# An 8-batch attention and routed-GELU kernel: first slots, last batch and last output re-ordered, one accumulation flag mended

**Profile.** One profiled execution on the slowest core, in us unless ns is written; L12 is line 12 of the kernel. 1 busy time (PEld: TensorE's weight loads), 2 busy tenths in 40 slices (PEclk: granted clock), 3 DMA queues, 4 the chain that ended last, 5 costly groups with the idle time before them and its releaser, 6 DMA issues.

```text
span 379.7 us, 7988 instructions
## 1 busy us (share of the span) xinstructions
PE 364.9 (96%) x2714; PEld 209.7 (55%) x2714; DVE 288.3 (76%) x887; ACT 313.7 (83%) x390; POOL 93.4 (25%) x88
## 2 busy tenths in 40 slices
PE   7999999999999999999999999999999999999882
PEld 7654444545554555545554555555554556766572
DVE  4964346689958897689958897689968894488987
ACT  3578988989889998889889998889889897889911
POOL 4010011012711073012711073012711071110235
PEclk9999999999999999999999999999999999999998
DMA  6479385795968685795768685795668296900001
GB/s 214 159 196 171 107 200 136 216 208 151 200 200 181 178 165 179 219 210 143 189 214 167 171 167 178 222 205 149 184 220 167 113 171 218 167 3 3 27 30 55
DMA packets 44056, 61.27 MB, mean 161 GB/s; under 512 B 15936, under 2 KB 29120, under 8 KB 44032
## 3 DMA queue, kind: packets, MB, share of 16 engines
q1 hardware_dynamic: 44032, 60.96, 63.7%
HBM read 36.83 MB, written 24.12 MB: 160 GB/s over the span
## 4 chain that ended last, share of the span: by engine, by line
PE 79%; DVE 12%; ACT 3%; issue 2%; DMA 2%; POOL 1%; SPq 1%; DVEq 0%; POOLq 0%
PE ps_m L513 28%; PE ps_o L643 25%; PE ps_s L620 18%; ACT pr L849 2%; PE ps_o L692 2%; PE ps_s L670 2%; PE ps_m L498 1%; PE ps_o L507 1%; DMA xn_b<-xn_blocks 1%; PE ps_m L597 1%; DVE higher L1325 1%; DVE split L1117 1%; DMA xn_blocks<-xn 1%; DVE xn_t L1094 1%; SPq L416 1%
## 5 line engine op out<-in xcount | busy, mean ns | idle before, releaser
L849 ACT ACTIVATE pr<-ps_s 128x1024 f32<-128x1024 f32 x256 | 248.8, 1030 | 32.5 <-PE ps_s L620 28.1
L643 PE MATMUL ps_o<-pr,v_x 128*32 128x512 f32 x896 | 107.7, 598 | 0.3 <-DVE v_in L1170 0.2
L620 PE MATMUL ps_s<-qk_st 48*128 48x512 f32 x448 | 84.3, 450 | 1.5 <-DVE qk_st L1128 0.8
L620 PEld LDWEIGHTS ps_s<-qk_st 48*128 48x128 f32 x448 | 36.6, 184 | 63.8 <-ACT pr L849 48.6
L1542 POOL TENSOR_TENSOR att_t<-att,att_t 128x512 fp32r<-128x512 f32 x14 | 18.0, 1287 | 142.3 <-ACT att_t L842 142.3
L643 PEld LDWEIGHTS ps_o<-pr,v_x 128*32 128x32 f32 x896 | 23.4, 109 | 50.0 <-issue 49.0
L1537 POOL TENSOR_TENSOR rstd<-ve,minus_half 128x4 f32<-128x4 f32 x14 | 16.6, 1182 | 103.6 <-DVE ve L997 103.6
L1100 DVE TENSOR_TENSOR split<-ps_m,split 128x512 fp32r<-128x512 f32 x32 | 22.0, 689 | 18.2 <-ACT split L835 18.2
L1142 DVE STREAM_TRANSPOSE o_x<-ps_o 128x512 f32<-128x512 f32 x28 | 20.1, 716 | 10.4 <-PE ps_o L643 10.4
L513 PE MATMUL ps_m<-wv,xn_t 128*128 128x256 f32 x192 | 26.9, 289 | 0.0
L513 PEld LDWEIGHTS ps_m<-wv,xn_t 128*128 128x128 f32 x192 | 23.6, 188 | 5.7 <-issue 5.7
(11 more groups left out here) (138 smaller groups left out, 502.0 us busy)
## 6 DMA issues: line engine op xcount, KB each, us to landing
qk_st<-qk_parts SPq DMA_DIRECT2D x62, 256.0 KB, 4.8
qk_parts<-split SPq DMA_DIRECT2D x28, 512.0 KB, 3.4
qk_st<-qk_parts SPq DMA_DIRECT2D x62, 128.0 KB, 5.7
out<-y_out SPq DMA_DIRECT2D x16, 256.0 KB, 3.0
x_in<-in_L_attn_x SPq DMA_DIRECT2D x7, 512.0 KB, 8.6
x<-in_L_attn_x SPq DMA_DIRECT2D x7, 512.0 KB, 3.8
xn_blocks<-xn SPq DMA_DIRECT2D x6, 512.0 KB, 2.6
xn_b<-xn_blocks SPq DMA_DIRECT2D x24, 128.0 KB, 3.3
```

The source lines that it names most:

```text
L620: mm = nc.tensor.matmul(ps_s[:, n % 2, tile * S:(tile + 1) * S], k_st[rows, pair, kc * P:(kc + 1) * P], q_st[rows, pair, :], start=True, s ...
L643: mm = nc.tensor.matmul(ps_o[j * VW:(j + 1) * VW, :], v_x[:, kc, GROUP * g + j, :], pr[:, p, kk, j, :], start=kc == 0, stop=kc == TC - 1)
L849: nc.scalar.activation(pr[:, r % 2, kk, 2 * pair:2 * pair + 2, :].rearrange("p j q -> p (j q)"), ps_s[:, n % 2, :], ACT.Sigmoid, scale=SCA ...
```

**Starting point.**

| | before |
|---|---|
| median of 3 runs | 381.25 us (381.16 to 382.58) |
| the profiled execution, its time | 381.53 us |
| its span in the trace | 379.7 us |
| PE busy | 364.9 us (96%) |
| ACT busy | 313.7 us (83%) |
| DVE busy | 288.3 us (76%) |
| POOL busy | 93.4 us (25%) |
| TensorE's granted clock, whole span | 0.996 |
| chain of waits, share by engine | PE 79%, DVE 12%, ACT 3%, issue 2%, DMA 2%, POOL 1%, SPq 1% |
| last 4.7 us (375.0 to 379.7) | DVE busy 2.11 us, PE, ACT idle |

**Reference program.**

```python
x = x + attn(layernorm(x))            # 16 heads of 16; weights sigmoid(q k^T * 0.25),
                                      # divided by (their sum over the keys + 1e-6); then Wo
def ffn(x):                           # B, L, D = 8, 512, 256
    k = int(L * 0.75)
    scores = einsum('bld,d->bl', x, w_router)
    _, top_idx = top_k(scores, k)
    selected = take_along_axis(x, top_idx)
    processed = gelu_tanh(einsum('bkd,de->bke', selected, w_block))
    return x.at[batch_idx, top_idx].set(processed)   # other rows pass through
x = x + ffn(layernorm(x))
```

**Patch.** At the start, `direct_slots` is spread between the low parts of the weights, in the order in which its inputs appear. In step `LAST`, batch 6's GELU goes from squares, gates and two VectorE products to a copy of h (`keep`) and, in the tail, four ScalarE activations (`late_gelu`); the copy of the score row and the low half of the attention go to VectorE; in quads 0, 3 and 7 the value sum is cut in two around a tile of scores; the two warm-ups of the step are gone. VectorE's list has layer norm 2 and the router of the last batch's first half inside the step, its statistics by `bn_aggr`, and the counts of `tail` in a new order. The base rows of chunks 0 and 1 are made by ScalarE (`half_affine`) instead of GpSimd; the last output goes in three requests. In `half_y` the accumulation of the two chunks in a bank begins once (`s == 0`), so that the first chunk's first half of the sum is kept.

```diff
-LAST_BANK = {("y", 0): 1, ("y", 1): 0, ("xt", 0): 2, ("xt", 1): 1, ("h", 0): 2, ("h", 1): 0}
+LAST_BANK = {("y", 0): 1, ("y", 1): 1, ("xt", 0): 2, ("xt", 1): 0, ("h", 0): 2, ("h", 1): 1}
-        WARM_TURN, WARM_NORM = 4, 15
-        WARM_LAST = {0: (4, 1, ("qk", LAST, 3)), 3: (4, 1, ("qk", LAST, 3))}
+        WARM_TURN, WARM_NORM = 3, 7
+                    if isinstance(b, int) and b == B:
+                        for n, own in enumerate((slice(0, 2), slice(2, 3), slice(3, 4))):
+                            sp.wait_ge(last_ready, n + 1)
+                            sp.dma_start(out_d[b - 1, :, own], y_out[:, own, :]).then_inc(turned, 16)
+                        return
             def half_y(i, pass_c):
...
-                                                  wo[:, r, c, :], start=c == 0 and n == 0,
+                                                  wo[:, r, c, :], start=c == 0 and s == 0 and n == 0,
             def half_h(i):
-                pe.wait_ge(half_taken["xt"], i + 1)
...
+                if i == 0:
+                    pe.wait_ge(half_taken["xt"], 1)
+                else:
+                    pe.wait_ge(half_xt_hi, 2)
+                for part in range(2):
+                    if part == 1:
+                        pe.wait_ge(half_taken["xt"], i + 1)
+                    passes = [(l, r) for l, r in PASSES if l == part]
...
             def last_step():
...
                     if r == 0:
                         weighted_sum(LAST - 1, QUADS - 1, 0, True)
+                        half_scores(2)
                         weighted_sum(LAST - 1, QUADS - 1, 1, True)
+                        half_scores(3)
+                    elif r in (3, QUADS - 1):
+                        half_sum(r - 1, (0, 1))
+                        half_scores(4 * r + 2)
+                        half_sum(r - 1, (2, 3))
+                        half_scores(4 * r + 3)
                     else:
                         half_sum(r - 1)
...
-                    if r in WARM_LAST:
-                        many, bank, (kind, m, i) = WARM_LAST[r]
-                        pe.wait_ge(taken[kind], nth(m, PER[kind], i))
-                        warm_up(many, ps_m[bank][:, 0:P])
             def tail():
                 half_sum(QUADS - 1)
-                pe.wait_ge(taken["h"], nth(LAST - 1, 2, 1))
+                pe.wait_ge(taken["y"], nth(LAST, 2, 0))
                 pe.wait_ge(half_att_lo, 3)
                 half_y(1, (0,))
+                pe.wait_ge(taken["h"], nth(LAST - 1, 2, 0))
+                half_xt(0)
+                half_sc(0)
                 pe.wait_ge(half_turned, QUADS)
                 warm_up(WARM_TURN)
-                half_xt(0)
                 pe.wait_ge(final_att_lo, 1)
                 half_y(1, (1,))
-                half_sc(0)
+                half_h(0)
                 warm_up(WARM_NORM)
-                pe.wait_ge(taken["y"], nth(LAST, 2, 0))
+                pe.wait_ge(taken["h"], nth(LAST - 1, 2, 1))
                 half_xt(1)
-                half_h(0)
                 half_sc(1)
...
+            def keep(b, i):                                   # ScalarE
+                act.wait_ge(ready["h"], nth(b, 2, i))
+                act.wait_ge(taken["h"], nth(b - 1, 2, i))
+                nc.scalar.copy(h_sig[:, i, :], ps_m[BANK["h", i]][:, :]).then_inc(taken["h"], 1)
+            def late_gelu(i):                                 # ScalarE
+                act.wait_ge(taken["h"], nth(LAST - 1, 2, i))
+                act.wait_ge(rank_done, nth(LAST - 1, 4, 2))
+                act.wait_ge(out_ready, nth(LAST - 2, 2, i))
+                for s in range(2):
+                    t = 2 * i + s
+                    op = nc.scalar.activation(h_out[:, t, :], h_sig[:, i, s * H:(s + 1) * H], ACT.Gelu_apprx_tanh,
+                                              scale=routed[:, t:t + 1])
+                op.then_inc(late_gelu_done, 1)
+            def half_affine():                                # ScalarE
+                act.wait_ge(affine_set, 1)
+                act.wait_ge(base_done, nth(LAST - 1, 2, 0))
+                for t in range(2):
+                    op = nc.scalar.activation(x1[:, t, :], x_in[:, t, :], ACT.Identity, bias=affine[:, 1, t:t + 1],
+                                              scale=affine[:, 0, t:t + 1])
+                op.then_inc(half_affine_done, 1)
             def tail():                                       # ScalarE
                 nc.scalar.activation(unused[:, :], minus_half[:, :], ACT.Gelu_apprx_tanh)
+                late_gelu(0)
+                half_hi(0)
                 half_hi_attention(3)
-                half_hi(0)
                 half_scores(0)
+                late_gelu(1)
+                half_affine()
+                half_gelu_of(0)
                 half_hi(1)
                 half_scores(1)
-                half_gelu_of(0)
                 half_gelu_of(1)
             def behind(b, on, r):                             # ScalarE
-                if r == 6 and on[-1]:
-                    if is_last(b):
-                        gate(b - 1, 0)
+                if r == 6 and on[-1] and not is_last(b):
                     gate(b - 1, 1)
-                if r == 0 and is_last(b):
-                    hi_attention(b - 1, 1)
-                if r == 5 and is_last(b):
-                    half_hi_attention(1)
-                    elif kind == "xt":
+                    elif kind == "xt" and not (is_last(b) and i == 1):
                         hi_part(kind, b + off, i, xn2_t, bank)
-                    elif kind == "sc":
+                    elif kind == "sc" and not is_last(b):
                         take_scores(b + off)
+                    elif kind == "h" and is_last(b):
+                        if i == 0:
+                            keep(b + off, 0)
+                            half_hi_attention(1)
             def step(b, on):                                  # ScalarE, behind the second sigmoid of a quad
+                        if is_last(b) and r == 1:
+                            hi_attention(b - 1, 1)
+                        if is_last(b) and r == 5:
+                            hi_part("xt", b - 1, 1, xn2_t, LAST_XT)
+                        if is_last(b) and r == 6:
+                            keep(b - 1, 1)
             def half_stats_2(i):                              # VectorE, from here on
...
+                for t in (2 * i, 2 * i + 1):
+                    op = nc.vector.bn_aggr(mv2[:, t, 0:2], stats2[:, t, :])
+                op.then_inc(half_stats, 1)
+                dve.wait_ge(half_stats, 3 * i + 2)
+                nc.vector.tensor_scalar(ve2[:, own], mv2[:, own, 1], EPS_LN, None, ALU.add).then_inc(half_stats, 1)
             def last_step():
                 normalise(b - 1, 3)
                 set_values(b)
+                lo_attention(b - 1, 1)
                 half_normalise(0)
...
                 half_normalise(3)
+                take_scores(b - 1)
+                count_higher(b - 1, (0, 1))
                 lo_part("xt", b - 1, 0, xn2_t)
                 lo_part("xt", b - 1, 1, xn2_t)
-                count_higher(b - 1, 0)
                 half_normalise(4)
-                count_higher(b - 1, 1)
+                count_higher(b - 1, (2, 3))
                 choose(b - 1)
-                gelu_arg(b - 1, 0)
-                gelu_arg(b - 1, 1)
                 last_base(b - 1, 0)
                 half_normalise(5)
+                half_residual(0)
+                half_chunk_stats(0)
+                half_stats_2(0)
                 last_base(b - 1, 1)
-                half_residual(0)
-                gelu(b - 1, 0)
                 half_normalise(6)
-                half_stats_2(0)
-                gelu(b - 1, 1)
+                half_norm_2(0)
+                chunk_router(0)
+                chunk_router(1)
             def tail():
                 half_normalise(QUADS - 1)
-                half_norm_2(0)
+                nc.vector.tensor_scalar(affine[:, 0, :], rstd2[:, 0:2], 1.0, None, ALU.add)
+                nc.vector.scalar_tensor_tensor(affine[:, 1, :], mv2[:, 0:2, 0], -1.0, rstd2[:, 0:2],
+                                               ALU.mult, ALU.mult).then_inc(affine_set, 1)
                 final_lo_attention()
-                chunk_router(0)
-                chunk_router(1)
+                half_lo(0)
+                dve.wait_ge(half_taken["sc"], 1)
+                dve.wait_ge(half_scored, 2)
+                count_in(0, 0, 2, 1)
+                count_ties(0)
                 half_residual(1)
+                half_chunk_stats(1)
                 half_stats_2(1)
-                half_lo(0)
+                count_in(1, 0, 1, 0)
+                count_in(1, 1, 2, 1)
+                count_ties(1)
                 half_norm_2(1)
                 chunk_router(2)
                 chunk_router(3)
-                dve.wait_ge(half_taken["sc"], 1)
-                count_in(0, 0, 2, 1)
-                count_ties(0)
```

(115 more changed lines are left out.)

8 lines of the change are left out of this document (5 added, 3 removed).

**Outcome.** The edit saved 1.4% of the run time.

The changed kernel takes 376.23 us (376.07 to 376.66, four runs) against 381.24 us: 5.01 us less at the medians (a ratio of 0.9869). Over all runs, with one long one of the kernel before (382.58 us), the ratio is 0.9862, with a 95% interval of 0.9839 to 0.9885.

What follows compares the result with a forecast made beforehand. The prediction took TensorE to bound the kernel between its ends; terms of about 0.6, 0.7, 1.2, 1.8 and at most 0.2 us summed to 4.3 to 4.5, less a little for waits: 377.2 us, between 375.0 and 379.8.

Steps and rivals of the forecast that it cites:

- the two ends: Start and end of the kernel, the only parts counted; the TensorE-bound stretch between them was taken as untouched by the change.
- Start: First scores: with slots spread out, TensorE's direct products set the start instead of a 0.80 us wait; about 0.6 us goes.
- The step: Last batch's step: cut sums in quads 0 and 3 and work off ScalarE close some half-microsecond waits; 0.7 us allowed.
- End of the step: Last sum to its turn: old GELU's second half and slow denominator leave, first half's norm and routers enter; 1.2 us allowed.
- Tail: Last norm to output, 7.2 us: shorter statistics, counts filling the root wait, first half's norm and routers earlier; some 1.8 us goes.
- Three output requests: Output at the kernel's end: sending it in three requests gives at most 0.2 us.
- Waits on ScalarE's longer tail: Tail: waits expected to reappear on ScalarE's longer tail; a little was taken off the summed gain for them.
- the way to 382.5 us: Tail: late GELUs and table load delay attention, GpSimd's outputs stretch VectorE; whole gain lost. Chance of slower: 0.06.

**Why the prediction was right in direction and range, and 1 us short of the gain.**

It said that TensorE bounds the middle and that only the two ends count. That held: from the first scores to the last batch's first scores the kernel takes 299.01 us before and 299.10 after. The main cause, and the largest part of the 5.01 us, is what VectorE's list holds in the last batch, and in which order. With batch 6's GELU put back into the last batch's step the kernel takes 377.59 us instead of 376.23, and with the counts of chunks 0 and 1 put back behind the last routers 377.28, so these two carry 1.36 and 1.05 us. (The GELU brings its gates back to ScalarE too, and in the trace 0.45 of its 1.56 us are theirs.) The other parts are smaller: with the first step's order put back the output comes 0.64 us later in the trace (376.51 us), with the value sums whole again 0.87 us later (median 378.15 us, but scattered by 3.3 us; the profiled execution took 376.95), with the score copy and the second high part back on ScalarE's old place 0.69 us (376.79 us). In the traces the five give 0.64 + 0.87 + 1.55 + 1.05 + 0.69 = 4.80 us of the 5.50 by which the output starts earlier. Parts undone one at a time need not add up. Two differences stand in the traces that no run undid alone: GpSimd's output of batch 6, which no longer runs beside a denominator of the step, and the shorter statistics of the last half (0.84 us before, 0.46 after).

Term by term the traces gave 0.5 and 1.0 us more than forecast at the start and in the step, and 0.2 and 0.3 less in the tail and at the output requests, so in the sum the misses partly cancel, which is luck. Point by point:

- **Start, 0.6 us forecast.** Right in mechanism: the first scores now follow TensorE's direct products, which end at 17.88 us, and no longer wait for slots. It is worth 0.86 us counted from the direct products (another 0.25 us came from an earlier begin of that execution), and the middle kept it: with the old order back, the first scores came 0.69 us later and the last batch began 0.67 us later.
- **The step, 0.7 us forecast for "some of its half-microsecond waits".** This is the step that failed, in size: the step gave 1.67 us up to the start of its last sum. Quads 0 to 3 gave 0.54, quads 4 and 5 0.77, quads 6 and 7 0.36. The forecast put one sum on the cut sums of quads 0 and 3 and on the work taken off ScalarE. It named the score copy without a price of its own, and it left out the second high part, although both stood ahead of the sigmoids of quad 5 in the trace before: 0.59 us for the score row and half of 1.11 us for the second high part, and TensorE's h waited behind those sigmoids. Putting both back made h 0.68 us later, 0.77 counted from the sum of quad 3. The cuts alone are worth 0.66 us up to the sum of quad 3; the cut in quad 7, which the forecast does not name, gave nothing up to the last turn.
- **End of the step, 1.2 us forecast.** It came out at 1.22: from the start of the last sum to its turn (VectorE's transpose of it) 3.31 us before, 2.09 after. Both named causes were there: the GELU's second half in the way, and a denominator of 1.08 us beside GpSimd's output, now 0.17. With the GELU alone put back this stretch takes 2.88 us, so its second half is worth 0.79. The other 0.43 is what GpSimd's output and the longer statistics had cost, less the layer norm and routers that came in; no run splits it further.
- **Tail, 1.8 us forecast.** 1.59 us: 0.39 up to the last norm (the statistics from 0.84 to 0.46 us, and counts before them that cost a little) and 1.20 from there to the output. The forecast had placed all 1.8 behind the last norm, where it read 7.2 us; but the statistics stand ahead of that norm, and so did the first half's norm and routers in the kernel before (363.02 to 364.75 us). Only the counts left that stretch: with them put back behind the routers the output came 1.05 us later.
- **Three output requests, at most 0.2 us forecast.** Nothing: from the first output operation to the end 4.16 us before and 4.26 after. The last request has half the bytes, and the end did not come sooner for it.
- **Waits on ScalarE's longer tail, for which a little was taken off.** Late GELUs and the table load held up nothing: the last half's attention is turned at 359.20 us and ScalarE takes it at 359.23, between two late GELUs. But a wait did come up: VectorE stands idle for 0.36 us until ScalarE's 0.40 us cast of that attention is done, which in the kernel before the first half's norm had covered. With whole sums, where ScalarE's last sigmoid ends 1.07 us later, ScalarE took the attention 0.22 us late. GpSimd's outputs, which now wait for the last low part of the attention and run from 360.17 to 362.71, stretched nothing: VectorE's residual took 0.69 us beside them, and 0.69 for the first half, without them. So the way to 382.5 us that the forecast feared did not open.

On the stretched denominator: before, GpSimd's output ran from 357.85 to 359.12 us, and the denominator that began at 358.07 ended at 359.15, when GpSimd was done. The Trainium skill, "SBUF — State Buffer", section "Who interferes with whom", says that VectorE and GpSimd share a pair of ports, that a VectorE operation of a kind that can use both ports (tensor_scalar is one) can contend with GpSimd, and that the one issued first holds the pair while the other is blocked. The trace agrees on the stall; in which mode the denominator ran it does not show. The same section of the Trainium skill says that a VectorE operation with at most one SBUF input, outside the modes that use both ports, does not contend. The trace agrees with that too: the low part and the residual, which read one of their two inputs from PSUM, kept their 0.68 and 0.69 us beside the outputs in the new tail. GpSimd's rows, before and after:

```profile
357.85 1.27 POOL L1562 TENSOR_TENSOR y_out<-base,h_out 128x512 f32<-128x512 f32 x1 [8.39 <-DVE h_out L1222]
```

```profile
360.17 2.54 POOL L1659 TENSOR_TENSOR y_out<-base,h_out 128x512 f32<-128x512 f32 x2 [4.80 <-DVE att_t L1351]
```

**What to carry to other kernels.**

Price an in-order list at the place where its consumer waits: 3.0 us of GELU products on a VectorE that is busy 76% of the time cost some 1.1 us in the trace (the GELU as a whole, with ScalarE's gates, 1.56), because their last two pairs stood directly ahead of turns that TensorE and the tail wait for. Work whose inputs are there belongs into the wait for another engine: in the tail five counts delayed the last norm by 0.14 us when two of them stood ahead of it and three in the wait for its root, and the output by 1.05 us when all stood behind. When the gaps of an engine are summed up, price the small copies ahead of its next operation too: here undoing the move of two copies cost 0.69 us in the trace, and undoing the cuts that close the gaps 0.87.

**What the runs showed of the hardware.**

- In the changed kernel's trace fewer warm-up products cost no clock: the granted clock stays at 1.00, the upper level of 2.4 GHz, in every stretch up to the output with 7 products instead of 15 ahead of the last transposes, and without the two groups in the step. In the last stretch, where TensorE does nothing, the mean is 0.64 before and 0.80 after. That is one trace: with the value sums whole again and as few warm-ups, four of six executions took 378.1 us or more at mean clocks of 0.989 to 0.994, against 0.996 and 0.997 in the other two. None of the four has a trace, so whether a lower clock made them longer is not shown.
- The change of ScalarE's table took 1.28 us, and little else: the last sigmoid ends at 356.34, the load begins at 356.35, and the first GELU, of 128x4, starts at 357.65. The Trainium skill, "ScalarE: Activation LUTs", section "What ACT_TABLE_LOAD costs", gives about 1.28 us for the load, which the row agrees with, and about 2.66 us for a whole switch, with a drain; here the way from the last sigmoid to the first GELU is 1.31 us, and the measurement decides.
- A bn_aggr on six statistics took about 0.13 us a chunk (two in 0.25 us); two of them, with one operation behind, replaced seven operations of 0.15 to 0.17 us.
